# Two-layer attention kernel: a biased copy of layer 0's result is stored, two VectorE steps move, the expert bias is added to the row first

**Trace summary.** One profiled execution on the slowest core, in us unless ns is written; L12 is line 12 of the kernel. 1 busy time (PEld: TensorE's weight loads), 2 busy tenths in 40 slices (PEclk: granted clock), 3 DMA queues, 4 the chain that ended last, 5 costly groups with the idle time before them and its releaser, 6 DMA issues.

```text
span 1235.4 us, 23428 instructions
## 1 busy us (share of the span) xinstructions
PE 1146.3 (93%) x8848; PEld 847.8 (69%) x8864; DVE 900.8 (73%) x1548; ACT 676.0 (55%) x1038; POOL 297.5 (24%) x315
## 2 busy tenths in 40 slices
PE   6889999999999999899999999884999999999996
PEld 5655656656656556566666666463999999999995
DVE  5667978887788788979989988585565665665662
ACT  3354566566575665655655654542565565565561
POOL 7330342423420211412232231242020110210210
PEclk9799999999999999999999999995999999999998
DMA  9113145243241531332352342457645945944810
GB/s 318 43 35 112 27 130 158 71 161 107 93 150 33 163 112 44 113 104 87 87 173 75 87 116 71 138 189 250 225 148 207 321 152 189 330 157 176 314 39 18
DMA packets 84637, 170.59 MB, mean 138 GB/s; under 512 B 9139, under 2 KB 9779, under 8 KB 82624
## 3 DMA queue, kind: packets, MB, share of 16 engines
q1 hardware_dynamic: 80704, 161.15, 40.0%
q0 software_dynamic: 3840, 8.18, 1.8%
HBM read 139.63 MB, written 34.14 MB: 141 GB/s over the span
## 4 chain that ended last, share of the span: by engine, by line
PE 57%; DVE 27%; issue 6%; ACT 4%; DMA 3%; POOL 1%; SPq 1%; DVEq 0%; POOLq 0%; ACTq 0%
PE bank L302 14%; PE bank L304 14%; PE bank L303 14%; DVE negm L1114 10%; PE bank L1689 3%; DVE inv L1174 2%; DMA c_full<-inv_scratch 2%; DVE cT_lo L1193 2%; PE bank L1769 2%; DVE xs L1209 1%; DVE amax L1233 1%; PE bank L1717 1%; PE bank L1585 1%; ACT probs L701 1%; DVE xT_lo L1154 1%
## 5 line engine op out<-in xcount | busy, mean ns | idle before, releaser
L701 ACT ACTIVATE probs<-bank 128x512 f32<-128x512 f32 x256 | 131.8, 602 | 73.3 <-PE bank L1696 73.3
L1114 DVE TENSOR_REDUCE negm<-bank 128x4 f32<-128x512 f32 x256 | 158.5, 682 | 11.3 <-PE bank L1652 10.1
L302 PE MATMUL bank<-tT_hi,w_hi 128*128 128x256 f32 x512 | 145.8, 285 | 1.5 <-DVE tT_lo L1509 1.5
L304 PE MATMUL bank<-tT_hi,w_lo 128*128 128x256 f32 x512 | 145.8, 285 | 0.0
L303 PE MATMUL bank<-tT_lo,w_hi 128*128 128x256 f32 x512 | 145.8, 285 | 0.0
L1503 DVE TENSOR_TENSOR w_lo<-w_raw,w_hi 128x2048 fp32r<-128x2048 f32 x32 | 73.3, 2290 | 71.5 <-ACT w_hi L964 71.5
L672 POOL DMA_INDIRECT out<-y_sb,tok_id x16 | 41.5, 2592 | 340.4 <-DVE y_sb L1535 338.0
L302 PE MATMUL bank<-xT_hi,wq_hi 128*128 128x512 f32 x256 | 108.7, 425 | 6.5 <-DVE xn L1243 3.4
L964 ACT ACTIVATE w_hi<-w_raw 128x2048 fp32r<-128x2048 f32 x32 | 61.2, 1913 | 84.2 <-PE bank L304 84.2
L302 PEld LDWEIGHTS bank<-tT_hi,w_hi 128*128 128x128 f32 x512 | 99.2, 194 | 3.0 <-issue 1.9
L304 PE MATMUL bank<-xT_hi,wq_lo 128*128 128x512 f32 x256 | 101.1, 395 | 0.0
(11 more groups left out here) (252 smaller groups left out, 2608.3 us busy)
## 6 DMA issues: line engine op xcount, KB each, us to landing
w_raw<-in_w SPq DMA_DIRECT2D x64, 1024.0 KB, 11.5
c_full<-inv_scratch SPq DMA_DIRECT2D x60, 256.0 KB, 4.5
xa<-in_x SPq DMA_DIRECT2D x32, 256.0 KB, 5.9
xb<-in_x SPq DMA_DIRECT2D x32, 256.0 KB, 2.8
x_scratch<-xs SPq DMA_DIRECT2D x32, 256.0 KB, 3.1
xa<-x_scratch SPq DMA_DIRECT2D x32, 256.0 KB, 5.1
xb<-x_scratch SPq DMA_DIRECT2D x32, 256.0 KB, 2.9
out<-xn SPq DMA_DIRECT2D x24, 256.0 KB
```

The costliest lines, as they stand in the source:

```text
L302: nc.tensor.matmul(out, a_hi, b_hi, start=start, stop=False)
L304: return nc.tensor.matmul(out, a_lo, b_hi, start=False, stop=stop)
L701: a.activation(probs[:, g, :], st_bank[g][:, :], ACT.Exp).then_inc(exp_done, 1)
L1114: v.tensor_reduce(negm[:, :, g, m], r_bank(m, g)[:, :].rearrange("p (j k) -> p j k", j=NSUB), AX.X, ALU.max, negate=True).then_inc(max_don ...
```

**Starting point.**

- time, median of 3 executions: 1239.06 us (1237.12 to 1244.24)
- profiled execution: its own time, span: 1237.12 us, 1235.4 us
- TensorE (PE) matmul busy: 1146.3 us, 93%
- VectorE (DVE) busy: 900.8 us, 73%
- ScalarE (ACT) busy: 676.0 us, 55%
- GpSimd (POOL) busy: 297.5 us, 24%
- expert loop, 850 us to the end: PE busy 369.5 of 385 us

**Reference program.**

```python
x = x + _L0_xattn_ref(_layernorm(x), ctx, seg, Wq, Wkv, Wo)      # x: (2, 2048, 512)
x = x + _L0_ffn_ref(_layernorm(x), rhs)                          # int8 product, 512 x 512
x = x + _L1_xattn_ref(_layernorm(x), ctx, ctx, in_w, in_b, out_w, out_b)
#   ... 16 heads over 128 keys;   return ctx @ out_w.T + out_b
x = x + _L1_ffn_ref(_layernorm(x), w_switch, b_switch, w1, b1, w2, b2)
#   each token goes to one of 8 experts, capacity 256 tokens each:
#   h = relu(buf_e @ w1 + b1);  y = h @ w2 + b2        # hidden width 2048
#   out = where(keep, y[slot], x) * scale
```

**Patch.**

- After `x2 = xs0 + xn` in layer 0, GpSimd also writes `xn = xs0 + bo` and it is stored to a second DRAM buffer, `x2b`. Layer 1 loads `xb` from there; its GpSimd additions are gone. `xn` is free for the next supertile when this store has landed. `bo_sb` has a buffer of its own.
- In round 9 VectorE's split of layer 1's output weights moves from ahead of the context split to behind the dequantising of row tiles 2 and 3, with the second half of the context split behind it.
- In round -1 the shift of x stands ahead of the second row maxima.
- In the expert loop `tok = b2 * scale + tok` is done before the last product ends, then `y = bank * scale + tok` for each row tile, the first as soon as its own product is done.

```diff
...
@@ -356,6 +360,7 @@
             load(wk_stage[1], chunked(wqkv1[:, D:2 * D]), ld_w["wk1"])
             load(wv_stage[1], chunked(wqkv1[:, 2 * D:3 * D]), ld_w["wv1"])
             load(bv_sb[:, :], bv1.to_broadcast([P, D]), ld_w["bv"])
+            load(bo_sb[:, :], bo1.to_broadcast([P, D]), ld_w["bo"])
 
             w1_u = w1.rearrange("e (k p) (u f) -> e u p k f", p=P, u=NU)
             w2_u = w2.rearrange("e (u c p) d -> e u p c d", p=P, u=NU)
@@ -405,7 +410,11 @@
 
             def bias_rows(s, j):
                 sp.wait_ge(res_done, NSUB * (s - 1) + j + 1)
-                load_x(s, j, xb, xb_load)
+                if layer(s) == 0:
+                    load_x(s, j, xb, xb_load)
+                else:
+                    sp.wait_ge(x2b_store[j], 16 * (s - NSUP + 1))
+                    load(xb[:, j, :], x2b_tiles[NSUB * (s - NSUP) + j, :, :], xb_load[j])
 
             def plain_rows(s, j):
                 n = NSUB * (s - NSUP) + j
@@ -436,8 +445,6 @@
                 if i == 7:
                     sp.wait_ge(wq_done, 2)
                     load(w_stage, chunked(wo1), ld_w["wo1"])
-                    sp.wait_ge(slot_zero, 16 * E * RT)
-                    load(bo_sb, bo1.to_broadcast([P, D]), ld_w["bo"])
                 if real(O) and not inverse_first:
                     inverse_rows(O)
                 if i == 1:
@@ -453,6 +460,10 @@
                             load(x2_tiles[n, :, :], xs0[:, j, 0:D], x2_store[j])
                         else:
                             plain_rows(TT, j)
+                    for j in range(NSUB if layer(TT) == 0 else 0):
+                        n = NSUB * TT + j
+                        sp.wait_ge(x2b_done, n + 1)
+                        load(x2b_tiles[n, :, :], xn[:, j, :], x2b_store[j])
                 if real(O):
                     for j in range(NSUB - 1):
                         bias_rows(O + 1, j)
@@ -607,11 +618,11 @@
                 pool.wait_ge(f_deq, NSUB * s + j + 1)
                 g_.tensor_tensor(xs0[:, j, 0:D], xs0[:, j, 0:D], xn[:, j, :], ALU.add).then_inc(x2_done, 1)
 
-            def bias_xb(s, j):
-                pool.wait_ge(xb_load[j], 16 * (s + 1))
-                if s == NSUP and j == 0:
+            def add_bias(s, j):
+                pool.wait_ge(x2_done, NSUB * s + j + 1)
+                if s == 0 and j == 0:
                     pool.wait_ge(ld_w["bo"], 16)
-                g_.tensor_tensor(xb[:, j, :], xb[:, j, :], bo_sb, ALU.add).then_inc(xb_biased, 1)
+                g_.tensor_tensor(xn[:, j, :], xs0[:, j, 0:D], bo_sb[:, :], ALU.add).then_inc(x2b_done, 1)
 
             def scatter_rows(s):
                 wait_apart(pool, r_slot, s - NSUP + 1)
@@ -631,12 +642,11 @@
                     continue
                 if real(TT):
                     tail_root(TT, 1)
-                if real(O) and layer(O) == 1:
-                    for j in range(NSUB):
-                        bias_xb(O, j)
                 if int8_tail:
                     for j in range(NSUB):
                         add_residual(TT, j)
+                    for j in range(NSUB):
+                        add_bias(TT, j)
                 if real(X) and X > 0:
                     x_root(X)
                 if real(F) and layer(F) == 0:
@@ -652,14 +662,8 @@
                     tail_root(O, 0)
 
             tail_root(LAST - 2, 1)
-            for j in range(NSUB):
-                bias_xb(LAST - 1, j)
             tail_root(LAST - 1, 0)
-            bias_xb(LAST, 0)
-            bias_xb(LAST, 1)
-            bias_xb(LAST, 2)
             tail_root(LAST - 1, 1)
-            bias_xb(LAST, 3)
             tail_root(LAST, 0)
             scatter_rows(LAST - 2)
             tail_root(LAST, 1)
@@ -750,7 +754,7 @@
             def tail_norm(s, j):
                 act.wait_ge(t_shift_done, 2 * s + j // 2 + 1)
                 if s <= NSUP:
-                    wait(act, x2_done, NSUB * (s - 1) + j + 1)
+                    wait(act, x2b_store[j], 16 * s)
                 elif s == LAST - 1:
                     act.wait_ge(sum_done, KC * NS)
                 elif s == LAST:
@@ -1195,17 +1199,18 @@
 
             def residual(s, j):
                 dve.wait_ge(o_done, NSUB * s + j + 1)
+                dve.wait_ge(xb_load[j], 16 * (s + 1))
                 if layer(s) == 0:
-                    dve.wait_ge(xb_load[j], 16 * (s + 1))
                     wait(dve, x2_store[j], 16 * s)
+                    wait(dve, x2b_done, NSUB * (s - 1) + j + 1)
                     if s == 0:
                         dve.wait_ge(v_done, 2 * B)
                 else:
-                    dve.wait_ge(xb_biased, NSUB * (s - NSUP) + j + 1)
                     if s < LAST:
                         wait(dve, slot_store[s % 2], 16 * NSUB * ((s - NSUP) // 2))
                     if s in (NSUP, NSUP + 1):
                         dve.wait_ge(x2_store[j], 16 * NSUP)
+                        dve.wait_ge(x2b_done, NT)
                 v.tensor_tensor(xs_of(s)[:, j, 0:D], out_bank(s, j)[:, :], xb[:, j, :], ALU.add).then_inc(res_done, 1)
 
             def tail_stat(s, h):
@@ -1364,8 +1369,6 @@
                         row_max(F, 0)
                     if fr:
                         q_low(F, 1)
-                    if i == NSUP + 1:
-                        wo_low(1)
                     if oo:
                         c_low(O, 0)
                         c_low(O, 1)
@@ -1375,6 +1378,8 @@
                     if int8_tail:
                         dequantise(TT, 2)
                         dequantise(TT, 3)
+                    if i == NSUP + 1:
+                        wo_low(1)
                     if oo:
                         c_low(O, 2)
                         c_low(O, 3)
@@ -1394,8 +1399,11 @@
                         place_counts(TT)
                     if fr:
                         q_low(F, 2)
+                    if i == -1:
+                        x_shifts(X)
+                    if fr:
                         row_max(F, 1)
-                    if xx and not route_tail:
+                    if xx and i > -1 and not route_tail:
                         x_shifts(X)
                     if route_tail:
                         place_scale(TT)
@@ -1523,16 +1531,20 @@
                                 ALU.subtract).then_inc(e_hlo, 1)
 
             def results(e):
-                dve.wait_ge(e_y, NU * (e + 1))
                 dve.wait_ge(b2_load, 16 * (e + 1))
                 dve.wait_ge(tok_load, 16 * RT * (e + 1))
                 wait(dve, y_store, 16 * RT * e)
-                for r in range(RT):
-                    v.tensor_tensor(y_sb[:, r, :], y_bank[r][:, :], b2_sb[:, :], ALU.add).then_inc(e_yb, 1)
                 v.tensor_copy(tok_id[:, :], tok[:, :, D].bitcast(i32)).then_inc(e_id, 1)
                 for r in range(RT):
+                    v.scalar_tensor_tensor(tok[:, r, 0:D], b2_sb[:, :], tok[:, r, D + 1:D + 2], tok[:, r, 0:D],
+                                           ALU.mult, ALU.add).then_inc(e_yb, 1)
+                for r in range(RT):
                     dve.wait_ge(e_yb, RT * e + r + 1)
-                    v.scalar_tensor_tensor(y_sb[:, r, :], y_sb[:, r, :], tok[:, r, D + 1:D + 2], tok[:, r, 0:D],
+                    if r == 0:
+                        dve.wait_ge(e_y0, e + 1)
+                    else:
+                        dve.wait_ge(e_y, NU * (e + 1))
+                    v.scalar_tensor_tensor(y_sb[:, r, :], y_bank[r][:, :], tok[:, r, D + 1:D + 2], tok[:, r, 0:D],
                                            ALU.mult, ALU.add).then_inc(e_yout, 1)
 
             dve.wait_ge(slot_store[0], SLOTS_ALL // 2)
@@ -2019,12 +2031,14 @@
                 pe.wait_ge(w_lo_done[1], c + 1)
                 pe.wait_ge(e_hlo, c + 1)
                 if u == 0:
-                    wait(pe, e_yb, RT * e)
+                    wait(pe, e_yout, RT * e)
                 for r in range(RT):
                     for f in range(UC):
                         mm = mm3(y_bank[r][:, :], h_hi[:, u % 2, f, cols128(r)], h_lo[:, u % 2, f, cols128(r)],
                                  w2_hi[:, u % 2, f, :], w2_lo[:, u % 2, f, :],
                                  u == 0 and f == 0, u == NU - 1 and f == UC - 1)
+                    if r == 0 and u == NU - 1:
+                        mm.then_inc(e_y0, 1)
                 mm.then_inc(e_y, 1)
 
             def expert(e, more):
```

More of the change, by code:

```diff
@@ L49, in build @@
     inv_dram = nc.dram_tensor("inv_scratch", [2, HPC, KC * SUP], fp32, kind="Internal").ap()
+    x2b_dram = nc.dram_tensor("x2b_scratch", [T, D], fp32, kind="Internal").ap()
     x_tiles = x.rearrange("(n p) d -> n p d", p=P)
+    x2b_tiles = x2b_dram.rearrange("(n p) d -> n p d", p=P)
     x2_tiles = x2_dram.rearrange("(n p) d -> n p d", p=P)
@@ L128, in build @@
         zrow = sb("zrow", [P, ROW], fp32)
+        bo_sb = sb("bo_sb", [P, D], fp32)
         amax, lscale, linv = sb("amax", [P, NSUB], fp32), sb("lscale", [P, NSUB], fp32), sb("linv", [P, NSUB], fp32)
```

(7 more changed lines are left out.)

**Predicted.** TensorE, busy 93% of the span, was taken as the bound, so only its waits, start or end count. 2.9 + 1.2 + 2.5 + 1 - 0.5 = 7.1 us off 1239.1 gave 1232.0 us, range 1227.0 to 1237.5.

**Effect.** Run time went down by 0.87%.

The change takes the kernel from 1238.09 us (median of 4) to 1227.79 us (median of 4): a ratio of 0.9913, 95% interval 0.9884 to 0.9941. The profiled execution took 1227.89 us; its span is 1226.2 us, against 1235.4 before.

The account below looks back on a forecast made before the run.

Parts of the forecast that it names:

- the start: Round -1: shift of x ahead of row maxima, ScalarE's query copy about 1.3 us earlier, next transposes following; 1.2 us gained.
- the end: Last expert: bias folded in ahead, one 0.7 us scaling after the last product, second scatter earlier; 2.5 us gained.
- the cost in layer 0: Layer 0: four 1.3 us GpSimd additions start the next x's root 1.7 us later, little shows; 0.5 us lost.
- the weight split: Round 9: split moved behind the dequantising, so about 2.9 us of TensorE's 3.4 us query product wait go.
- layer 1: Layer 1: 32 bias additions leave GpSimd and no longer disturb VectorE, which never waited for them; 1 us gained.
- The danger named for the other side: Layer 0: later root and store hold up about seven rounds, 24 us against 7, about 1256 us; slower given 0.05.

**Why the prediction was right in its sum and wrong in two of its terms.**

The prediction was 1232.0 us, with a range of 1227.0 to 1237.5; 1227.79 us were measured, near the lower end of it. The ratio is 0.9913 (0.9884 to 0.9941). The direction and the range held. Of its five terms the start and the end were about right, and the cost in layer 0 is too small to be resolved. The other two, the weight split and layer 1, were wrong by about 5 us each, in opposite directions, and nearly cancelled: that the sum came near is luck.

**The main cause: GpSimd no longer holds VectorE up in layer 1.** From round 10 to round 14 the profile gained 5.9 us, of a span that fell by 9.2. VectorE does the same instructions in 185.1 us there instead of 201.7. Before, GpSimd's 1.3 us additions of the bias ran beside VectorE's small copies and shifts, and a copy of two columns took 1.26 us instead of 0.17, a shift 1.25 instead of 0.16, four products of 128x512 from two SBUF tiles 3.59 us instead of 2.50. With GpSimd adding rows of the same size that nobody reads or waits for, and everything else as in the changed kernel, those copies and shifts take 1.27 and 1.32 us again, the rounds take 231.5 us instead of 223.4, and the kernel 1233.28 us instead of 1227.79. With the bias itself back on GpSimd it takes 1232.80 us. The delayed shift reaches TensorE over ScalarE: before, ScalarE sat idle 2.6 us for the shift ahead of normalising the last rows, and 0.5 after. Its copies of the weighted sums stand behind that, and TensorE waited 2.3 us for them in these five rounds; after, that wait is gone. In all, TensorE's listed waits in these rounds fell from 7.9 to 3.8 us, and its busy time for the same 1875 matmuls from 221.4 to 219.3; the way of the rest was not followed.

This is what the Trainium skill describes under "SBUF — State Buffer", "Who interferes with whom": VectorE and GpSimd share a pair of SBUF ports that one instruction holds from its start to its end, and "A DVE instruction with two SBUF inputs contends with a GpSimd instruction that reads SBUF". It counts copies among the forms that can take both ports, so by that rule it is the copy and the two-input forms that suffer. The trace agrees: right behind the shift that was held up, four bn_stats of VectorE, which read one SBUF tile each, took 2.46 us although the first two ran beside GpSimd's next addition, and 2.47 with no addition near.

**The step that failed for layer 1.** The prediction said that VectorE never waited for the bias additions, so their removal was worth 1 us. The premise is true: no row has VectorE waiting for `xb`. But the list of waits holds semaphore waits alone. A held-up VectorE instruction stands in this trace as busy, with a time that is too long for its size. 1.26 us for 128x2 elements stood in the trace of before; set against the 0.15 us of its neighbour it would have given 2.2 us per round for the copy and shift and 1.1 for the products, 3.3 us of VectorE per round, 16.6 us measured over the five rounds. The term was mis-sized: 1 us against 5.9.

**The step that failed for the weight split.** The prediction took TensorE's 3.4 us wait for the bank of the query product, and called 2.9 of it gained by moving the 2.97 us split behind the dequantising. That wait did go; the round got longer, 54.1 us instead of 51.6. VectorE works from 508 to 524 us in this round with only 0.6 us of pauses. A split moved within that queue shortens nothing that lies behind it: TensorE did the query product early and then waited 3.0 us for the row maxima at the queue's end. With the split alone put back, round 9 took 50.6 us at a clock of 1.00.

Two things make up the 3.5 us between them. The first is the order: with the moved split and the clock held at 1.00 by twelve matmuls put into that wait, the round took 52.0 us, 1.4 more (52.5 and 52.6 in two kernels that also have GpSimd adding rows in this round). VectorE needed 13.4 us instead of 11.7 to get to the last row maxima, because three of its steps beside GpSimd's additions of layer 0's result were longer (2.74 us instead of 2.28 for the weight split, which in its old place is over before they begin, 3.47 instead of 3.03 for the second half of the context split, 1.61 instead of 1.40 for two dequantising steps), and because it first paused 0.5 us for TensorE's product. In the trace it looks like the hold-up of layer 1; no run took GpSimd's additions out of this round. The second is the clock, about 2 us: in the changed kernel TensorE stood still from 521.3 to 524.3 us and then worked at 1.2 GHz, a granted clock of 0.50, until 530. In three kernels with the moved split in which it fell there, the round took 53.5 to 54.6 us. The section "HAM oscillation — how this bites in real kernels" of "TensorE: Matmul & The Clock Gate" in the Trainium skill warns that idle gaps bring the array back to half clock; the traces show it behind some of these waits and not behind others, since with the bias back on GpSimd the same wait of 3.0 us left the clock at 1.00. In the kernel before the clock also fell in this round, to 0.62 and 0.53 from 516 to 520 us, behind the wait of 3.4 us; the prediction did not count that, and it is part of what the kernel before lost there.

That the move costs time as a whole was not resolved: with the split back the kernel took 1227.28 us against 1227.79. In its profiled execution a fall of the clock in another round took 3.1 us.

**The end** was forecast at 2.5 us and gave 2.1: from the last matmul to the end 9.2 us instead of 11.3. With the bias added to the last product again it was 11.3 us. The forecast took the last scatter to follow its row after 0.9 us; it began 1.2 us after it (1217.86 to 1219.05).

**The start** was forecast at 1.2 us, from a query copy of ScalarE that would come 1.3 us earlier. That copy began at 42.16 us instead of 43.50, as forecast, and the end of round -1 came 2.1 us earlier; in six kernels with the shift ahead of the row maxima it stands at 50.7 to 52.1 us, in two with it behind at 52.6 and 52.8. So the start gives 0.5 to 2 us, and the forecast's size is inside that.

**Layer 0** was forecast to pay 0.5 us. Rounds 1 to 8 took 389.5 us instead of 389.0, but seven kernels with the second copy took 388.3 to 389.5 there, so this agreement is luck: no cost was resolved. The root of x ended later and VectorE's shift waited for it, 3.8 us in seven waits of at most 0.6, with TensorE's round at 48.4 us in most of them as before. The danger named for the other side, a hold-up of every round of layer 0 that would end at 1256 us, did not come: the stores of the second copy landed in 2.0 us.

One more part of the gain is luck, as far as these runs show: from the last round to the last slot numbers the changed kernel took 68.4 us, and 70.1 before. With the shift and the last step undone it also took 68.5, and in the five other runs 70.0 to 70.7, two of which have no bias additions either. In the two short ones the clock was 1.00 from 772 to 790 us; in each of the six others it fell in that stretch, to a mean of 0.79 to 0.96 over 8 or 10 us. No part of the change was shown to cause it.

**What to carry to other kernels.**

Read the durations of the smallest instructions of VectorE beside GpSimd's timeline, not the waits alone: a copy of two columns as long as a GpSimd instruction is a hold-up that no list of waits shows, and work taken off GpSimd can pay on VectorE even when nobody waits for it. Before moving a VectorE instruction, see what GpSimd does at its new place. Within a stretch where an engine's queue is full without a pause, moving one instruction behind another moves the waits of its consumers and doesn't shorten them; look first at what stands at the queue's end. A gain read from one wait should be checked against the next wait that can take its place, and against the clock that TensorE has after it. Before a small term is called right, compare the same stretch in kernels that share its code.

**What the runs showed of the hardware that was not expected.**

- A held-up VectorE instruction ended with GpSimd's addition, however small it was itself: 128x2 elements took 1.26, 1.27 and 1.32 us beside additions of 1.28 to 1.31 us, 0.15 to 0.17 us without.
- The hold-up goes both ways: two of GpSimd's additions of layer 0's result took 4.59 us beside VectorE's weight split and 2.99 us with the split in its old place, where it is over before they begin.
- GpSimd adding a row to itself took 1.04 us for 128x512, adding two different rows 1.27 to 1.31. With a semaphore wait between the additions, as in the first case, the shift slipped through in 0.14 us.
- The scatters of the expert loop show 1029 ns each on GpSimd after the change and 2592 before, with a longest of 7.3 us before and 1.1 after. They run beside other parts of VectorE's queue now; why they are shorter was not tried, and they set the end only in the last expert.
- The same wait of TensorE, 3.0 us at the same place, was followed by half clock in three executions and by full clock in two.
